# Constant products on TensorE from its first instruction, early channel totals in another bank, and a new order of all engine programs

**Profile.** The page is one execution under the profiler, slowest core; times in us unless marked ns, Lnnn a source line. Parts: engine busy times, 40 slices in busy tenths (PEclk is TensorE's granted clock), DMA queues, the critical chain, the costliest instruction groups (busy, mean ns, idle before and its releaser), DMA issues.

```text
span 257.9 us, 4692 instructions; the slowest of 8 cores (249.8 to 257.9 us)
## 1 busy us (share of the span) xinstructions
PE 237.7 (92%) x1618; PEld 143.7 (56%) x1618; DVE 210.8 (82%) x382; ACT 169.4 (66%) x291; POOL 130.6 (51%) x227
## 2 busy tenths in 40 slices
PE   0473899999999999999999999999999999999994
PEld 0353789999798765444343444444444444444594
DVE  0598479999989998799699996777994488999984
ACT  1026147958796999968797799944955563966341
POOL 2330022445803228429396429654169899649940
PEclk9999579999999999999999999999999999999999
DMA  5999979991048529996889997899885000017955
GB/s 132 250 236 325 257 226 262 319 324 53 27 138 253 239 51 222 360 345 170 265 304 213 186 290 288 152 234 273 281 223 224 0 3 0 1 42 211 310 213 206
DMA packets 17447, 52.28 MB, mean 203 GB/s; under 512 B 2192, under 2 KB 2832, under 8 KB 17424
## 3 DMA queue, kind: packets, MB, share of 16 engines
q1 hardware_dynamic: 17424, 51.99, 67.8%
HBM read 47.78 MB, written 4.19 MB: 202 GB/s over the span
## 4 chain that ended last, share of the span: by engine, by line
PE 88%; DMA 7%; SPq 3%; DVE 0%; issue 0%; ACT 0%; DVEq 0%
PE z L1445 21%; PE z L1447 21%; PE z L1448 21%; DMA w_raw<-w_t 7%; PE hb L1333 6%; PE tp L1313 5%; PE hb L1335 3%; PE red L1404 3%; PE z L1456 1%; PE z L1458 1%; PE z L1457 1%; SPq L312 1%; PE hb L1381 1%; PE red L1345 1%; SPq L331 1%; PE z L1345 0%
## 5 line engine op out<-in xcount | busy, mean ns | idle before, releaser
L1448 PE MATMUL z<-yt_hi,w_lo 128*128 128x512 f16 (+2 forms) x320 | 103.8, 334 | 0.0
L1447 PE MATMUL z<-yt_lo,w_hi 128*128 128x512 f16 (+2 forms) x320 | 103.8, 334 | 0.0
L1445 PE MATMUL z<-yt_hi,w_hi 128*128 128x512 f16 (+2 forms) x320 | 102.9, 334 | 0.0
L549 POOL TENSOR_TENSOR xo<-xo 128x1024 f32<-128x1024 f32 x16 | 38.4, 2422 | 25.2 <-DVE xo L1085 12.6
L516 POOL TENSOR_SCALAR ve<-mv 128x2 f32<-128x2 f32 (+1 forms) x20 | 9.0, 448 | 74.9 <-DVE mv L924 58.9
L1445 PEld LDWEIGHTS z<-yt_hi,w_hi 128*128 128x128 f16 x320 | 31.0, 99 | 26.7 <-issue 2.5
L1448 PEld LDWEIGHTS z<-yt_hi,w_lo 128*128 128x128 f16 x320 | 31.3, 98 | 25.3
L1447 PEld LDWEIGHTS z<-yt_lo,w_hi 128*128 128x128 f16 x320 | 31.3, 98 | 24.1
L921 DVE BATCH_NORM_STATS2 bn<-xo 128x6 f32<-128x512 f32 x50 | 31.7, 677 | 13.8 <-DMA xo<-x_nat 13.6
L688 ACT ACTIVATE yt_hi<-tp 128x512 f16<-128x512 f32 x32 | 18.1, 595 | 23.6 <-PE tp L1313 23.4
L921 DVE BATCH_NORM_STATS2 bn<-xr 128x6 f32<-128x512 f32 x50 | 31.6, 674 | 0.0
(11 more groups left out here) (148 smaller groups left out, 382.3 us busy)
## 6 DMA issues: line engine op xcount, KB each, us to landing
xo<-x_nat SPq DMA_DIRECT2D x32, 512.0 KB, 8.4
xr<-x_nat SPq DMA_DIRECT2D x32, 512.0 KB, 9.5
w_raw<-w_t SPq DMA_DIRECT2D x16, 512.0 KB, 9.6
xr<-x_t SPq DMA_DIRECT2D x16, 256.0 KB, 4.9
out_t<-xo SPq DMA_DIRECT2D x15, 256.0 KB, 2.8
g<-a_t SPq DMA_DIRECT2D x2, 512.0 KB, 11.5
b_pre<-lora_b SPq DMA_DIRECT2D x1, 320.0 KB, 7.8
b_pre<-lora_b SPq DMA_DIRECT2D x1, 192.0 KB, 15.1
```

The costliest lines, as they stand in the source:

```text
L549: q.tensor_tensor(second, second, first, ALU.add).then_inc(s_fold, 1)
L1445: mm(out, w_hi[:, w, ks], yt_hi[:, k, cols], start=(k == 0 and (start == 0 or f == GROUPS - 1)), stop=False)
L1447: mm(out, w_hi[:, w, ks], yt_lo[:, k, cols], start=False, stop=False)
L1448: mm(out, w_lo[:, w, ks], yt_hi[:, k, cols], start=False, stop=False)
```

**Old kernel.**

| what | value |
|---|---|
| time, median of 3 runs | 260.34 us (259.61 to 262.22) |
| time of the profiled execution | 259.72 us |
| its span, slowest core (core 4) | 257.9 us |
| spans of cores 0 to 7 | 255.1, 249.8, 256.8, 250.3, 257.9, 251.9, 250.0, 254.5 us |
| granted clock of cores 0 to 7 | 0.991, 0.999, 0.984, 0.999, 0.978, 0.991, 1.000, 0.993 |
| busy on core 4: TensorE, VectorE, ScalarE, GpSimd | 237.7, 210.8, 169.4, 130.6 us |
| bytes moved by DMA on core 4 | 52.28 MB, mean 203 GB/s |

**Reference program.**

```python
# L0_attn_x: (2, 2048, 2048) f32; W_base (2048, 2048), E = 8 experts, R = 16
xn = layernorm(x)                                   # over the last axis
# attention over the batch pair n, m at each position l
scores = einsum('lnc,lmc->lnm', q, q) / sqrt(c)     # q = transpose(xn, (2, 0, 1))
msg = einsum('lnm,lmc->lnc', softmax(scores), q)
s = xn + transpose(msg, (1, 2, 0))
# ffn
logits = einsum('bsd,ed->bse', xn, W_router) + b_router
weights = sparsemax(logits)
h = einsum('bsd,edr->bser', xn, lora_A)
expert_out = einsum('bser,bse,ero->bso', h, weights, lora_B)
g = silu(einsum('bsd,od->bso', xn, W_base) + b_base + expert_out)
out = x + s * g
```

**Change tried.** Four things. TensorE begins with constant products (`warm`) as soon as the tile of ones is set, in portions that wait for the landing of tile 0's halves and for its statistics; short portions stand between the first steps. They are written to `z[0]` in place of `red`. The totals of the router block and of weight blocks 0 and 1 are written to `red` in place of `hb`, so neither they nor the first hidden product wait for each other's readers; block 1's channel sums move from `red` to a part of `z[1]`. The lists of all engines get a new order: in the queue of loads, weight block 0 stands ahead of tile 2, and the two small vectors go behind tile 3.

```diff
-        sums = hb[:, 2 * AUG:CH]
 def gram_bank(b=None):
-    return z[1] if b is None else (z[2], red)[b]
+    return z[1][:, 0:2 * P] if b is None else (z[2][:, 0:P], z[1][:, 2 * P:3 * P])[b]
+def sums(first, last):
+    return (red if first < 2 + 3 * GRAMS else hb[:, 2 * AUG:CH])[:, first:last]
...
 # SyncE, the queue of loads
     load_own(0)
     load_rest(0)
-    load_vectors()
     load_own(1)
     load_rest(1)
+    load_a(0)
     load_a(1)
-    load_a(0)
+    load_b(0)
+    load_w(0, 1)
     load_w(0, 0)
     load_own(2)
-    load_b(0)
-    load_w(0, 1)
     load_w(1, 0)
+    load_rest(2)
     load_w(1, 1)
-    load_rest(2)
     load_own(3)
+    load_rest(3)
+    load_vectors()
...
 # VectorE
     scales(0, 2, [64, 42])
+    lora_b_scale(0)
     tile_lo(0, 3)
-    lora_b_scale(0)
     tile_lo(1, 0)
     aug_lo(0)
+    gram_sum(0)
     aug_lo(1)
+    block_scale(0)
     aug_lo(2)
-    gram_sum(0)
     aug_lo(3)
-    block_scale(0)
-    stats(2, 0)
     weights_lo(0, 0)
     weights_lo(0, 1)
     weights_lo(0, 2)
+    stats(2, 0)
+    stats(2, 1)
     weights_lo(0, 3)
-    stats(2, 1)
...
 # TensorE
 def bank_read():
     if hiddens:
         pe.wait_ge(s_hraw, hiddens)
-    if totals:
-        pe.wait_ge(s_scale, totals)
+    if late_totals:
+        pe.wait_ge(s_scale, 1 + GRAMS + late_totals)
 def total(b):
     if b < GRAMS:
         pe.wait_ge(s_gsum, b + 2)
+        pe.wait_ge(s_scale, b + 1)
     else:
         pe.wait_ge(s_ssq, 3 * (b - GRAMS + 1))
-    bank_read()
+        bank_read()
...
-def warm(n):
+def warm(n, *ready):
+    if ready:
+        pe.wait_ge(*ready)
     for _ in range(n):
-        mm(red[:, 0:2 * P], warm_f16[:, 0:P], warm_f16[:, :], start=True, stop=True)
+        mm(z[0][:, 0:2 * P], warm_f16[:, 0:P], warm_f16[:, :], start=True, stop=True)
...
-pe.wait_ge(s_const, CONST)
+pe.wait_ge(s_const, 2)
+warm(30)
+warm(10, s_xo[0], 16)
+warm(12, s_xr[0], 16)
+warm(10, s_mv, 1)
+warm(8)
 pe.wait_ge(s_ident, 1)
-pe.wait_ge(s_mv, 1)
-warm(16)
+warm(4)
+warm(4)
+warm(4)
+warm(3)
+warm(3)
+warm(3)
 transposes(0, 0)
-warm(6)
 transposes(0, 1)
 transposes(0, 2)
-warm(3)
 gram_aug(0)
 gram_aug(1)
 total_aug()
 transposes(0, 3)
 transposes(1, 0)
 transposes(1, 1)
+warm(3)
 gram(0, 0)
 gram(0, 1)
+warm(3)
+warm(3)
+total(0)
+warm(3)
+warm(3)
 transposes(1, 2)
 transposes(1, 3)
+hidden(0)
 gram(1, 0)
-total(0)
-hidden(0)
+warm(3)
 base(0, 0, 4, tile=0, part="high")
...
```

More of the change, by code:

```diff
@@ L379, in _ @@
+            load_own(4)
+            load_w(2, 0)
+            load_w(2, 1)
             load_rest(4)
[L380 to L383, removed]
+            load_rest(5)
+            load_own(8)
             load_own(5)
             load_own(9)
+            load_w(3, 0)
+            load_own(6)
             load_rest(6)
-            load_rest(5)
             load_own(7)
-            load_w(3, 0)
+            load_rest(7)
+            load_rest(9)
@@ L390, in _ @@
+            load_own(10)
+            load_b(1)
             load_w(3, 1)
[L391 to L395, removed]
             load_rest(8)
             load_rest(10)
-            load_rest(9)
+            load_w(4, 0)
+            load_own(13)
+            load_rest(11)
+            load_own(12)
             load_own(11)
-            load_own(10)
-            load_own(12)
-            load_rest(11)
             load_rest(12)
+            load_w(4, 1)
@@ L404, in _ @@
             load_own(14)
+            load_own(15)
             load_rest(13)
-            load_w(4, 0)
-            load_w(4, 1)
             load_rest(14)
-            load_own(15)
             load_rest(15)
-            load_own(17)
-            load_rest(17)
             load_own(16)
             load_rest(16)
+            load_rest(17)
+            load_own(17)
+            load_rest(19)
             load_rest(18)
+            load_rest(20)
             load_own(18)
-            load_rest(20)
+            load_rest(21)
@@ L418, in _ @@
             load_own(19)
-            load_rest(19)
+            load_own(20)
             load_own(21)
-            load_own(20)
-            load_rest(21)
+            load_rest(22)
             load_own(22)
-            load_own(23)
-            load_rest(22)
             load_w(5, 0)
             load_rest(23)
-            load_own(24)
             load_rest(24)
+            load_rest(25)
+            load_own(23)
             load_own(25)
@@ L432, in _ @@
             load_w(5, 1)
-            load_rest(25)
+            load_own(24)
+            load_own(26)
             load_rest(27)
-            load_w(6, 1)
-            load_own(26)
             load_own(27)
             load_own(29)
+            load_w(6, 1)
+            load_own(28)
+            load_rest(28)
+            load_rest(31)
+            load_xt(0)
+            load_w(6, 0)
             load_rest(29)
-            load_rest(28)
             load_own(30)
-            load_own(28)
             load_rest(30)
             load_own(31)
-            load_rest(31)
-            load_w(6, 0)
+            load_w(7, 1)
             load_xt(1)
-            load_xt(2)
-            load_w(7, 0)
-            load_xt(7)
-            load_xt(6)
[L452 to L463, removed]
+            load_xt(8)
+            load_w(7, 0)
+            load_xt(3)
+            load_xt(5)
+            load_xt(7)
+            load_xt(9)
+            load_xt(2)
+            load_xt(4)
+            load_xt(10)
+            load_xt(11)
+            store(2)
+            store(1)
+            load_xt(6)
             load_xt(12)
             load_xt(14)
-            store(2)
+            store(4)
+            load_xt(13)
+            load_xt(15)
             store(0)
+            store(9)
             store(8)
-            load_xt(15)
-            load_xt(13)
+            store(5)
+            store(7)
+            store(12)
+            store(3)
+            store(11)
+            store(13)
             store(10)
             store(6)
-            store(9)
-            store(7)
-            store(12)
             store(14)
-            store(5)
-            store(13)
-            store(11)
             store(15, 0)
@@ L588, in _ @@
             pair_factors(13)
+            fold(6, 1)
             pair_factors(14)
             pair_factors(15)
-            fold(6, 1)
+            put_together(0)
             fold(7, 1)
-            put_together(0)
             put_together(1)
@@ L598, in _ @@
             put_together(5)
+            add_x(0)
             put_together(6)
             put_together(7)
+            add_x(1)
             put_together(8)
             put_together(9)
-            add_x(0)
-            add_x(1)
+            put_together(10)
             add_x(2)
@@ L611, in _ @@
             put_together(13)
+            add_x(5)
             put_together(14)
-            put_together(15)
-            add_x(5)
             add_x(6)
             add_x(9)
+            put_together(15)
             add_x(10)
@@ L769, in _ @@
             tile_hi(2, 2)
+            tile_hi(2, 3)
+            hidden_out(1)
             squares(2, 1)
-            tile_hi(2, 3)
             normalise(3)
@@ L776, in _ @@
             normalise(4)
+            weights_hi(2, 0)
+            tile_hi(3, 3)
+            tile_hi(4, 0)
+            diff_squared(0)
+            weights_hi(2, 1)
+            diff_squared(1)
             hidden_out(2)
-            tile_hi(3, 3)
-            squares(3, 0)
-            tile_hi(4, 0)
             tile_hi(4, 1)
-            diff_squared(0)
-            diff_squared(1)
             tile_hi(4, 2)
@@ L786, in _ @@
             tile_hi(4, 3)
+            tile_hi(5, 0)
             hidden_out(3)
-            tile_hi(5, 0)
             tile_hi(5, 1)
             tile_hi(5, 2)
-            weights_hi(2, 0)
-            weights_hi(2, 1)
             normalise(6)
-            hidden_out(4)
+            normalise(7)
             tile_hi(5, 3)
             mixed_hi(0)
+            hidden_out(4)
             tile_hi(6, 0)
@@ L800, in _ @@
             tile_hi(6, 3)
+            squares(3, 0)
+            hidden_out(5)
             squares(3, 1)
-            normalise(7)
-            hidden_out(5)
             tile_hi(7, 0)
             tile_hi(7, 1)
+            tile_hi(7, 2)
             gate(0)
@@ L808, in _ @@
             hidden_out(6)
+            tile_hi(7, 3)
             diff_squared(2)
-            tile_hi(7, 2)
-            tile_hi(7, 3)
+            diff_squared(3)
             row_sums(10)
-            diff_squared(3)
             row_squares(10)
@@ L843, in _ @@
             entry0(10)
+            squares(5, 0)
             row_sums(23)
-            row_squares(23)
             diff_squared(8)
             diff_squared(9)
+            row_squares(23)
+            squares(5, 1)
             diff_squared(10)
-            squares(5, 0)
-            squares(5, 1)
             entry0(11)
+            gate(6)
             row_sums(25)
+            diff_squared(11)
             row_squares(25)
```

(172 more changed lines are left out.)

50 lines of the change are left out of this document (20 added, 30 removed).

**Estimate beforehand.** TensorE was taken to bound the kernel once its products run, cores differing in when they start; 5 to 6 us gained at best on a slow core, less 1 to 2 us of new waits, left some 4 us: 256.0 us, 252.5 to 260.5.

**After the run.** Run time went down by 1.2%.

The changed kernel took 255.83 us (median of 4 runs, 255.34 to 257.96) beside 259.98 for the kernel before; the ratio is 0.9875, 95% interval 0.9837 to 0.9912. The ratio compares only fast executions, those in which no die ran at a lower granted clock throughout, and is not the quotient of the two medians, which is 0.984. The profiled execution took 256.22 us with a span of 254.4 us.

The account below looks back on a forecast made before the run.

Parts of the forecast that it names:

- a likely gain of over 1%: Whole kernel: faster by over 1% at chance 0.63, within 1% at 0.28, slower by over 1% at 0.09.
- 5 to 6 us at the start of a slow core: Start of TensorE's stream: the summed gain on a slow core at best, against about 2 us on a quick one.
- 1 to 2 us given back: VectorE, busy 9.56 of 10 us from 40 to 50 us: an earlier stream meets no slack, 1 to 2 us of new waits.
- three sources: Start of a slow core: earlier block 0 landing, first hidden product freed from waits, and constants keeping the clock up.
- the landing of the first weight block (block 0): Load queue: vector loads and half a megabyte of tile 2 leave the way, so block 0 lands 1.5 to 2 us earlier.
- the gain from the constants: TensorE's start: clock up more often, hidden products from 4.8 to about 2.8 us, cold stretch ahead up to 1 us shorter.
- The first hidden product no longer stands behind other work: TensorE's start: no wait for block 0's scale, its sum not behind transposes of tile 1 and half of block 1: about 1 us.
- A quick core was to gain 2 us: Start of TensorE's stream on a quick core: the gains were to sum to about 2 us.
- The prediction's way to a slower kernel: Hidden products wait for router low parts behind block 0's sums, clock falls there, waits up to 60 us: 262 us; slower 0.09.

**Why the prediction was right, and where its steps were off.**

The prediction was 256.0 us, 252.5 to 260.5, for a likely gain of over 1%; the kernel took 255.83, a ratio of 0.9875 (0.9837 to 0.9912, so a gain of 0.9 to 1.6%). The sum came out nearly right with several of its terms off, and that is partly luck. It had 5 to 6 us at the start of a slow core and 1 to 2 us given back; slowest core against slowest core it was 6.35 us and 2.9 us. The gain at the start was to come from three sources, and the landing of the first weight block (block 0) was under-estimated while the gain from the constants was over-estimated.

- **The main cause is the order of the first loads, together with engine lists that fit it.** The prediction took block 0's earlier landing for one of three gains, 1.5 to 2 us. With the head of the queue of loads put back as it was and everything else kept, the kernel was at 0.9988 of the time before: the whole gain was gone, and the latest core's first base product stood at 34.42 us again, against 30.04 in the changed kernel and 35.80 before. With the new head alone, on the old lists, it was at 1.0032: the latest first base product came at 32.04 us, but TensorE, which had no wait behind it before, then waited 2.7 to 4.9 us on seven of eight cores: on four of them mostly for VectorE's low halves, on three mostly in stops that the profile gives no releaser. Neither part gives the gain without the other. Which of the new lists are needed was not tried.
- **The landing was under-estimated: this is the term that was most off.** The prediction counted half a megabyte at the rate of those microseconds, 1.5 to 2 us. The last half of block 0 landed 5.0 us earlier, slowest core against slowest core (26.1 to 21.1), and VectorE's sum of it began 3.7 us earlier (27.43 to 23.74). The reason is shown only in part. With the two 4 KB vector loads alone put back behind tile 0, the ratio was 0.9938, half of the gain, but the block landed at 22.8 us on the latest core and the first base product came at 30.41, only 0.4 us later than in the changed kernel. With half of tile 2 and the LoRA rows alone put back between the halves of the block, the ratio was 0.9892, not to be told from the change, and the landing 22.9 us. With the whole head of the queue as before the landing was 26.3 us, more than these two delays together. The slowest core had moved 3.7 to 4.5 MB by 20 us where the vectors were early and 4.7 to 5.0 where they were late; 8 KB cannot account for that by their bytes. The Trainium skill, "DMA: Bandwidth & Descriptors", section "Specifications", asks for at least 512 B per transfer for the full rate; the trace agrees in that about 250 more packets under 512 B go with the lost bytes, but the next tile's loads were also issued 1.0 to 1.5 us later behind the vectors, and no run separates the two. Why cores differ so much in what they lose is not shown.
- **The first hidden product no longer stands behind other work, about 1 us: right.** From VectorE's sum to the total on TensorE it was 2.25 us and is 0.35; from the sum to the first hidden product it was 3.55 and is 2.12, a gain of 1.4 us. That the totals are in another bank was not tried by itself. In the changed kernel block 0's scale was done 0.6 us before the first hidden product on the slowest core (25.29 against 25.86), so a wait for it would cost nothing there.
- **The constants were to keep the clock up, shrink the hidden products from 4.8 to 2.8 us and the stretch ahead of them by up to 1 us: right on the hidden products, wrong on the way and too large in sum.** The clock still falls on five of eight cores (0.69 from 20 to 25 us on core 0), but ahead of the hidden products, while TensorE is not what anything waits for: core 0 starts its base products at 28.59 us and core 3, whose clock never fell, at 28.57. With the constants as they were before, the clock fell at the hidden products instead (0.66 from 25 to 30 us on core 1), and from block 0's total to the first base product it took 6.07 us instead of at most 5.36 on six cores; the ratio was 0.9942 (0.9888 to 0.9996). So they are worth about 0.7 us of the start there. On the two other cores of that run the granted clock was 1.00 through this stretch, and it took 4.42 us: without a fall, the constants cost about 0.9 us.
- **A quick core was to gain 2 us: wrong.** The earliest first base product went from 27.94 to 28.18 us and the quickest span from 249.8 to 251.4. On those cores VectorE's chain (statistics, low halves, scales) is what block 0's total waits for last, in both kernels: 23.87 us on the quickest core before, 22.82 on the quickest after. What that won was lost behind it: from the total to the first base product it took 4.07 us on that core before, 0.87 us of it a wait for block 0's scale, and takes 5.36 now without any wait. TensorE is simply given more work in that stretch: nine constant products (1.0 us), the last transposes of tile 1 (0.9 us, which stood ahead of the total before) and half of block 1's sums (0.5 us). On the two slowest cores of before the same stretch took 6.0 and 6.1 us at the low clock, and there the 5.36 us are a gain. The prediction's way to a slower kernel, hidden products that wait for the low parts of the router block, did not come: no core of the changed kernel has such a wait.
- **1 to 2 us were to come back because VectorE is full from 40 to 60 us: the size is 1.0 to 2.9 us, the place another.** No core waits there, though VectorE is as full as before (9.69 of 10 us from 40 to 50 us). From the first base product to the end it was 221.8 to 222.4 us and is 222.9 to 225.0. On every core 0.83 us go at block 3's total at 84 to 86 us: the total shares a bank with the hidden products, and ScalarE reads the one ahead of it only after two gates and a table load of 1.28 us. ScalarE's list had the gates there before; TensorE's new order moved that hidden product ahead of the LoRA products that release them. On the slowest core another 0.9 us go waiting for GpSimd. The rest is not broken down.

**What to carry to other kernels.**

Read the critical start of a kernel core by core: a change that helps only the cores whose data lands late gives its gain to the slowest core and stops at the next engine's chain, so count on the spread and not on the mean. Try the first loads without small ones among them: two of 4 KB at the head of the queue went with half of this gain. A new order of loads has to come with new lists for the engines, since here an earlier start on the old lists turned into waits and gained nothing. Constant products take time of their own once TensorE is what others wait for, so count them there.

**What the runs showed that was not expected.**

- Two loads of 4 KB, early in the queue, went with fewer bytes on the slowest core in the first 20 us: 3.7 to 4.5 MB against 4.7 to 5.0.
- Two parts of the old head of the queue that cost almost nothing at the start one at a time (block 0 landed at 22.8 and 22.9 us on the latest core, first base product at 30.4 us each) do not add up to the whole old head (26.3 and 34.4 us).
- A fall of the granted clock to 0.69 costs nothing where TensorE is not the engine that others wait for; constants can be of use by moving the fall there.
- A total in a bank that it shares with other products waits for their reader or makes them wait for its own: moved three microseconds later, the total went through at once, and the hidden product directly behind it waited 0.8 us until VectorE had made the scale from it.
